# Looked-up tables padded to 1024 rows on 128 partitions, one transfer per phase, ids broadcast to 128 partitions, and two waits moved

**Profiler page.** One profiled execution on the slowest core, in us unless ns is written; L12 is line 12 of the kernel. 1 busy time (PEld: TensorE's weight loads), 2 busy tenths in 40 slices (PEclk: granted clock), 3 DMA queues, 4 the chain that ended last, 5 costly groups with the idle time before them and its releaser, 6 DMA issues.

```text
span 161.6 us, 2818 instructions; the slowest of 8 cores (153.7 to 161.6 us)
## 1 busy us (share of the span) xinstructions
PE 135.3 (84%) x964; PEld 75.0 (46%) x964; DVE 88.8 (55%) x125; ACT 18.9 (12%) x46; POOL 53.3 (33%) x56
## 2 busy tenths in 40 slices
PE   0009876198994999999999999899999999998894
PEld 0006453154641644545445645554564468453581
DVE  0019900991565268656877777668868560656100
ACT  0300311001100110101101001110010400120043
POOL 1575047200760064553234442514310230523000
PEclk9999999857999699999999999999999999999999
DMA  1755549830550336352461596001000000000000
GB/s 42 183 145 146 174 143 243 227 127 7 147 170 8 84 99 195 73 167 61 174 219 47 165 274 233 16 18 20 1 15 4 0 0 0 4 0 0 0 0 4
DMA packets 6713, 14.68 MB, mean 91 GB/s; under 512 B 1991, under 2 KB 2504, under 8 KB 6572
## 3 DMA queue, kind: packets, MB, share of 16 engines
q1 hardware_dynamic: 4642, 11.90, 23.9%
q0 software_dynamic: 1536, 1.58, 5.8%
q10 hardware_dynamic: 522, 1.03, 1.9%
HBM read 14.50 MB, written 0.00 MB: 90 GB/s over the span
## 4 chain that ended last, share of the span: by engine, by line
PE 71%; DMA 9%; issue 8%; DVE 6%; SPq 3%; another core or an unknown queue 1%; ACT 1%; DVEq 0%; ACTq 0%
PE t_ps L366 37%; PE z_ps L381 17%; DMA wanted<-lookup_ids_in 9%; PE e_ps L338 5%; DVE prod L445 3%; PE h_ps L389 2%; DVE k_sb L451 2%; PE t_ps L358 2%; PE e_ps L389 2%; PE t_ps L412 2%; PE h_ps L328 1%; SPq L287 1%; PE e_ps L328 1%; PE t_ps L418 1%
## 5 line engine op out<-in xcount | busy, mean ns | idle before, releaser
L445 DVE TENSOR_TENSOR prod<-t_ps,e_t 128x1024 f32<-128x1024 f32 x57 | 68.1, 1220 | 39.8 <-PE t_ps L366 36.4
L366 PE MATMUL t_ps<-e_t,k_sb 64*128 64x256 f32 x480 | 65.2, 403 | 7.7 <-DVE prod L445 5.2
L272 POOL DMA_INDIRECT stage<-table,idx x48 | 45.4, 947 | 70.6 <-PE t_ps L366 37.7
L366 PEld LDWEIGHTS t_ps<-e_t,k_sb 64*128 64x128 f32 x480 | 44.4, 191 | 35.3 <-issue 32.3
L381 PE MATMUL z_ps<-prod,sel 128*32 128x512 f32 x248 | 33.0, 604 | 0.6 <-DVE prod L445 0.5
L338 PE MATMUL e_ps<-prod,looked_in 125*64 125x256 f32 x64 | 10.0, 482 | 12.9 <-issue 12.2
L451 DVE TENSOR_SCALAR prod<-wanted,row_of 125x256 f32<-125x256 int32 x32 | 9.0, 357 | 11.4 <-DMA wanted<-lookup_ids_in 11.4
L280 POOL TENSOR_TENSOR prod<-t_sb,e_t 128x1024 f32<-128x1024 f32 x3 | 7.1, 2363 | 21.9 <-ACT t_sb L487 21.9
L338 PEld LDWEIGHTS e_ps<-prod,looked_in 125*64 125x64 f32 x64 | 6.4, 175 | 15.8 <-issue 15.0
L451 DVE TENSOR_SCALAR k_sb<-wanted,row_of 125x256 f32<-125x256 int32 x32 | 9.3, 354 | 7.8 <-issue 7.8
L338 PE MATMUL e_ps<-k_sb,looked_in 125*64 125x256 f32 x64 | 11.5, 492 | 2.1 <-DVE k_sb L451 1.3
(11 more groups left out here) (24 smaller groups left out, 29.6 us busy)
## 6 DMA issues: line engine op xcount, KB each, us to landing
w_sb<-w_in SPq DMA_DIRECT2D x1, 1024.0 KB
looked_in<-table ACTq DMA_DIRECT2D x4, 250.0 KB
wanted<-lookup_ids_in SPq DMA_DIRECT2D x4, 250.0 KB
looked_in<-table SPq DMA_DIRECT2D x4, 250.0 KB
k_sb<-k_in SPq DMA_DIRECT2D x1, 960.0 KB
k_sb<-k_in SPq DMA_DIRECT2D x1, 896.0 KB
k_sb<-k_in SPq DMA_DIRECT2D x1, 832.0 KB, 5.4
stage<-table,idx POOLq DMA_INDIRECT x48
```

The costliest lines, as they stand in the source:

```text
L272: pool.indirect_dma_start(stage[:, p, sub, field, :], None, tables[2 * p + field], bass.IndirectOffsetOnAxis(ap=idx[:, column:column + 1]. ...
L366: last = nc.tensor.matmul(t_ps[:, slot, 2 * a + b, :], k_sb[rows, col:col + 2 * DIM], e_t[rows, m, :], start=b == 0, stop=b == 1)
L445: nc.vector.tensor_tensor(by_pairs(prod_slot(i)), by_pairs(t_ps[:, i % T_SLOTS]), rows_of(i), ALU.mult).then_inc(items_multiplied, 1)
```

**Timings so far.**

| what | value |
| --- | --- |
| median time of 3 executions | 163.86 us (162.76 to 164.07) |
| profiled execution, own time | 163.16 us |
| profiled execution, span of the slowest core | 161.6 us |
| spans of the 8 cores | 153.7 to 161.6 us |
| TensorE busy | 135.3 us (84% of the span) |
| VectorE busy | 88.8 us (55%) |
| chain that ended last: TensorE | 71% |
| chain that ended last: DMA of the broadcast ids | 9% |
| granted TensorE clock from 28.1 to 40.5 us | 0.72 of full |

**Reference program.**

```python
e = stack([tbl_f[ids[:, f]] for f in range(32)], axis=1)   # 2048 x 32 x 64
row, col = triu_indices(32, k=1)                           # 496 pairs
z = einsum('bni,oni,bno->bn', e[:, row], kernel, e[:, col])
h = concatenate([z, dense_ctx], axis=1)                    # 2048 x 512
h = maximum(h @ W_top1 + b_top1, 0)
h = maximum(h @ W_top2 + b_top2, 0)
y = h @ W_top3
```

**Patch.** The tables of the four looked-up phases are padded with zero rows to 1024, and both tables of a phase lie in one array of 128 partitions x 2 fields x 8 rows x 64, loaded by one transfer. The ids, the row numbers and the one-hots take 128 partitions where they took 125. VectorE waits for the broadcasts of phases 4 and 6 just before the first one-hot of each, no longer for both ahead of item 0; by the schedule the first one-hot of phase 6 stands before item 3. ScalarE waits for the index list `idx` before it issues the tables of phases 0 and 2. GpSimd's gathers, the weights and the order on SyncE are as they were.

```diff
-LOOKUP_ROWS, LOOKUP_CHUNKS = 1000, 8
-LOOKUP_PARTITIONS = LOOKUP_ROWS // LOOKUP_CHUNKS
+LOOKUP_CHUNKS = 8
...
-        wanted = sb("wanted", [LOOKUP_PARTITIONS, len(LOOKUP_PHASES), 2, N], I32)
-        row_of = sb("row_of", [LOOKUP_PARTITIONS, LOOKUP_CHUNKS])
+        wanted = sb("wanted", [128, len(LOOKUP_PHASES), 2, N], I32)
+        row_of = sb("row_of", [128, LOOKUP_CHUNKS])
...
             engine.dma_start(wanted[:, n], lookup_ids[2 * n:2 * n + 2].unsqueeze(0).to_broadcast(
-                [LOOKUP_PARTITIONS, 2, N])).then_inc(wanted_loaded[n], 16)
+                [128, 2, N])).then_inc(wanted_loaded[n], 16)
 
         def load_tables(engine, n):
-            for field in range(2):
-                engine.dma_start(looked_in[:, n, field], tables[2 * LOOKUP_PHASES[n] + field].rearrange(
-                    "(p j) d -> p j d", j=LOOKUP_CHUNKS)).then_inc(lookups_loaded[n], 16)
+            engine.dma_start(looked_in[:, n], lookup_tables[n]).then_inc(lookups_loaded[n], 16)
...
-                pe.wait_ge(lookups_loaded[n], 2 * 16)
+                pe.wait_ge(lookups_loaded[n], 16)
...
-            for n in range(2, 4):
-                dve.wait_ge(wanted_loaded[n], 16)
             for i in range(ITEMS):
                 for n, j in one_hots_before(i):
+                    if j == 0:
+                        dve.wait_ge(wanted_loaded[n], 16)
                     one_hot_chunk(n, j)
...
+            act.wait_ge(idx_loaded, 16)
             load_tables(act, 0)
             load_tables(act, 1)
```

More of the change, by code:

```diff
@@ L144, in wait_multiplied, with dlrm_tower @@
         engine.wait_ge(vector_sem, by_vector(i))
-def dlrm_tower(nc, ids, lookup_ids, lookup_rows, tables, k_phases, k_tails, w1, b1, w2, b2, w3, dense,
+def dlrm_tower(nc, ids, lookup_ids, lookup_rows, tables, lookup_tables, k_phases, k_tails, w1, b1, w2, b2, w3, dense,
                sel_in, ident_in, y_out):
@@ L162, in dlrm_tower @@
         idx = sb("idx", [128, PHASES * 2 * SUBS], I32)
-        wanted = sb("wanted", [LOOKUP_PARTITIONS, len(LOOKUP_PHASES), 2, N], I32)
-        row_of = sb("row_of", [LOOKUP_PARTITIONS, LOOKUP_CHUNKS])
+        wanted = sb("wanted", [128, len(LOOKUP_PHASES), 2, N], I32)
+        row_of = sb("row_of", [128, LOOKUP_CHUNKS])
         stage = sb("stage", [128, PHASES, SUBS, 2, DIM])
-        looked_in = sb("looked_in", [LOOKUP_PARTITIONS, len(LOOKUP_PHASES), 2, LOOKUP_CHUNKS, DIM])
+        looked_in = sb("looked_in", [128, len(LOOKUP_PHASES), 2, LOOKUP_CHUNKS, DIM])
         e_t = sb("e_t", [128, PHASES, N])
@@ L171, in dlrm_tower @@
         prod = sb("prod", [128, PROD_SLOTS // 2, 4, 2, N])
-        one_hot = [prod[0:LOOKUP_PARTITIONS, 2 * n:2 * n + 2].rearrange("p a q j n -> p (a q j) n").rearrange(
+        one_hot = [prod[:, 2 * n:2 * n + 2].rearrange("p a q j n -> p (a q j) n").rearrange(
             "p (c f) n -> p c f n", f=2) for n in range(2)]
-        one_hot += [k_sb[0:LOOKUP_PARTITIONS, unit_col(m, 0):unit_col(m, 0) + LOOKUP_CHUNKS * 2 * N].rearrange(
+        one_hot += [k_sb[:, unit_col(m, 0):unit_col(m, 0) + LOOKUP_CHUNKS * 2 * N].rearrange(
             "p (c f n) -> p c f n", c=LOOKUP_CHUNKS, f=2) for m in (13, 10)]
@@ L545 @@
     wanted = give_split("lookup_ids_in", wanted.reshape(CORES, N, -1).transpose(0, 2, 1))
-    rows = np.arange(LOOKUP_ROWS, dtype=np.float32).reshape(LOOKUP_PARTITIONS, LOOKUP_CHUNKS)
+    rows = np.arange(128 * LOOKUP_CHUNKS, dtype=np.float32).reshape(128, LOOKUP_CHUNKS)
     rows = give("lookup_rows_in", rows)
@@ L550 @@
     dense = give_split("dense_in", dense.transpose(0, 3, 4, 2, 1))
-    tables = [give(f"table_{f}", np.asarray(inputs[f"tbl_{f}"])) for f in ORDER]
+    looked_up = [f for pair in LOOKUP_FIELDS.values() for f in pair]
+    tables = [None if f in looked_up else give(f"table_{f}", np.asarray(inputs[f"tbl_{f}"])) for f in ORDER]
+    lookup_tables = []
+    for p, pair in LOOKUP_FIELDS.items():
+        both = np.zeros((128, 2, LOOKUP_CHUNKS, DIM), np.float32)
+        for field, f in enumerate(pair):
+            table = np.asarray(inputs[f"tbl_{f}"]).reshape(-1, LOOKUP_CHUNKS, DIM)
+            both[:len(table), field] = table
+        lookup_tables.append(give(f"lookup_table_{p}", both))
     k = np.asarray(inputs["L0_rec_kernel"])
@@ L578 @@
     y = nc.dram_tensor("y_out", (1, N), F32, kind="ExternalOutput").ap()
-    dlrm_tower(nc, ids, wanted, rows, tables, k_phases, k_tails, w1, b1, w2, b2, w3, dense, sel, ident, y)
+    dlrm_tower(nc, ids, wanted, rows, tables, lookup_tables, k_phases, k_tails, w1, b1, w2, b2, w3, dense, sel, ident, y)
     in_maps = [{**repeated, **{name: a[core] for name, a in per_core.items()}} for core in range(CORES)]
```

**Predicted.** The prediction took the id broadcasts to bound the kernel's start. Item 0's 5.3 us and the clock's 2 us, with nothing for the first look-up, summed to about 7.3 us: 156.6 us, range 153.0 to 160.5 us.

**After the run.** Change in run time: -5.6%.

The changed kernel takes 155.02 us (median of 4, 154.34 to 155.28) against 163.97 us (median of 4, 162.76 to 164.96). The ratio is 0.944, with a 95% interval of 0.928 to 0.961, so it is faster by about 9 us. In the profiled execution the slowest core's span fell from 161.6 to 152.1 us; the eight cores spread over 146.2 to 152.1 us.

A forecast was written before the change was run, and what follows sets the result against it.

The forecast's parts named there:

- Item 0 multiplied when formed, 5.3 us: At the start, item 0 is multiplied as soon as formed, at 25.23 and not 30.50 us: 5.3 us gained.
- The clock, 2 us: Around 32 to 40 us TensorE's clock should not fall; phase-4 look-up takes 3.67 for 5.68 us: 2 us gained.
- The first look-up, nothing either way: At the first look-up, ids come sooner but tables are issued about 4 us later: counted as nothing.
- The case I gave for slower: First tables land at about 22 us, first two look-ups and item 0 move back 10 us: 168 us; slower, chance 0.05.
- Loads over 128 partitions land faster: At the start, fewer and larger transfers land faster, so the third and fourth broadcast are no longer waited for; no separate size.

**Why the prediction was right.**

**The main cause.** Before, VectorE waited ahead of item 0 for two broadcasts of ids, the second of which it needs only at item 3. That one landed at 28 to 29 us on six cores and at 33 us on two. So item 0, formed at 25.2 us on core 7, was multiplied at 30.4. TensorE, with two result slots, stood still behind it and came back at the lower clock: eight matmuls of an item took 2.08 us, for 1.14 earlier. VectorE's wait on core 0, where the trace names the broadcast, and on core 7, and TensorE's on core 7, in the kernel before:

```profile
27.95 2.31 DVE L451 TENSOR_SCALAR k_sb<-wanted,row_of 125x256 f32<-125x256 int32 x8 [7.49 <-DMA wanted<-lookup_ids_in]
...
28.16 2.34 DVE L451 TENSOR_SCALAR k_sb<-wanted,row_of 125x256 f32<-125x256 int32 x8 [7.78 <-issue]
...
31.89 2.08 PE L366 MATMUL t_ps<-e_t,k_sb 64*128 64x256 f32 x8 [4.34 <-DVE prod L445]
```

From there to the end TensorE is nearly always busy, so the loss stays. The kernel before shows this within one execution: on cores 2 and 3, where the broadcast landed 5 us later than on cores 0 and 1, item 0 was multiplied at 35.7 and 35.1 us for 30.2 and 30.4, and the spans were 160.2 and 159.7 us for 154.2 and 153.7. Moving the two waits, with every load as before, took the kernel from 164 to 154.5 us. Keeping all wide loads but making that one broadcast land at 30 us behind the old waits lost the whole gain again: 165.96 us, ratio 1.000 (0.991 to 1.009).

**Both halves of the change, one loss.** The prediction named the moved wait and the faster landing together, without saying that either is enough. The runs showed that: the moved waits alone gave 154.5 us, the new layout alone (wide and merged loads, waits in their old place) 154.2 us, both 155.0 us. They take away the same wait, so they do not add up. In the kernels that keep the old place of the wait, the time follows the landing of the broadcast:

| kernel with the waits ahead of item 0 | fourth broadcast in, us | item 0 multiplied, us | ratio of the time to before |
| --- | --- | --- | --- |
| before (core 7) | 28.1 | 30.4 | 1 |
| ids alone on 128 partitions (core 5) | 23.2 | 25.7 | 0.959 |
| all wide (core 7) | 21.9 | 24.2 | 0.946 |
| all wide, that broadcast issued late (core 3) | 30.1 | 32.4 | 1.000 |

Between the two columns lie 2.3 to 2.5 us of eight one-hots. All wide, it lands 0.3 us before TensorE begins to form item 0 (22.3 us), and item 0 is then multiplied 0.8 us after it was formed: landing sooner could not gain more than that there. The last row fits only roughly. Its broadcast came 2 us later than that of the first row; its median is 2.2 us above that of the kernel before, measured beside it, where the ratio says 1.000.

**Item 0 multiplied when formed, 5.3 us.** The forecast counted the time from the forming of item 0 to its multiplication as gained. Right. On core 7 it moved from 30.43 to 24.68 us, 5.75 us, of which about 0.7 us is an earlier first look-up.

**The clock, 2 us: the mis-sized term.** The forecast counted only what the phase-4 look-up, the one behind TensorE's pause, lost to the lower clock (5.68 for 3.67 us) and summed to 7.3 us; measured was 9 us. On core 7 the changed kernel led by 5.75 us at the multiplication of item 0, 8.3 us at the end of the phase-4 look-up, 8.3 us at the start of the phase-6 look-up, 9.0 us at its end and 10.9 us at the end of the span. On cores 0 and 1, which have no pause in the phase-6 look-up, the spans fell by 8.0 and 6.1 us. So of the 3.6 us that the sum lacks on core 7, 1.0 us lies up to the phase-6 look-up and 2.6 us in it and behind it. The rows by stretch show what was left out. They are busy times of TensorE, its weight loads, VectorE, ScalarE and GpSimd; then the granted clock (0.50 is 1.2 of 2.4 GHz), the DMA share and GB/s. First core 7 of the kernel before:

```profile
32.00:36.00 4.00, 4.00 (x18) 2.37 (x20) 4.00 (x10) 0.00 (x0) 0.00 (x0) 0.50 0.36 128
36.00:40.00 4.00, 3.62 (x24) 1.89 (x20) 1.05 (x4) 0.27 (x2) 0.00 (x0) 0.74 0.05 20
...
52.00:56.00 4.00, 4.00 (x24) 2.53 (x20) 0.48 (x2) 0.63 (x2) 0.00 (x0) 0.60 0.19 37
```

The same stretches of core 7 in the changed kernel:

```profile
32.00:36.00 4.00, 3.81 (x30) 2.33 (x32) 2.38 (x6) 0.83 (x3) 2.85 (x3) 1.00 0.53 148
36.00:40.00 4.00, 3.73 (x32) 1.73 (x29) 2.51 (x5) 0.00 (x0) 2.82 (x3) 1.00 0.67 172
...
52.00:56.00 4.00, 3.93 (x34) 2.13 (x32) 2.69 (x3) 0.00 (x0) 1.88 (x2) 1.00 0.43 140
```

Before, TensorE had stood idle for 4.3 us ahead of 31.9 us, and the clock fell. Over the three stretches that is at most 4 x 0.50 + 4 x 0.26 + 4 x 0.40 = 4.6 us of TensorE time, an estimate; with 5.75 us it makes 10.4, near the 10.9 us that core 7 gained (161.6 to 150.7 us). The part from 52 to 56 us follows a pause in the phase-6 look-up that the changed kernel has too. With the waits put back in the changed kernel, core 7 had 0.83 and 0.74 from 40 to 48 us after it. Of the four cores with that pause, two had a clock of about 0.6 from 52 to 56 us before (cores 6 and 7), and none a lowered clock from 40 to 56 us in the changed kernel. So that part of the gain is not shown to belong to the change, and may be chance.

**The first look-up, nothing either way.** Right. ScalarE issues the first tables 1.7 us later than before on core 7 (2.8 for 1.1 us), where the forecast had about 4, and its wait taken out of the changed kernel gave 154.8 us. The case I gave for slower, tables landing at 22 us, did not come near: the first look-up started at 9.8 to 12.1 us over the cores.

**Loads over 128 partitions land faster.** They land sooner, but the trip itself is not shorter, and here the forecast had the way wrong. With all loads wide and the waits in their old place, the fourth broadcast landed at 21.9 us on core 7, for 28.1. SyncE issued it at 8.3 us, for 16.9. From issue to landing that is 13.6 us, for 11.2 before; over the cores it is 10.1 to 14.0 us, for 11.2 to 15.8. With only the ids on 128 partitions it was issued at 11.6 to 13.0 us and took 10.8 to 12.2. So the gain is that SyncE came to it sooner. In the kernel before SyncE needed 7.30 us on core 7 to issue the two phase-4 tables ahead of it, with the ids alone wide 1.44 us for the same two loads, and with all wide 0.61 us for one. The kernel before:

```profile
6.79 7.30 SPq L252 DMA_DIRECT2D looked_in<-table  x2
...
16.88 0.58 SPq L247 DMA_DIRECT2D wanted<-lookup_ids_in  x1
```

All wide, with the waits in their old place:

```profile
6.33 0.61 SPq L251 DMA_DIRECT2D looked_in<-lookup_table  x1
...
8.31 0.66 SPq L247 DMA_DIRECT2D wanted<-lookup_ids_in  x1
```

Issued late, at 24.8 to 27.2 us behind the weights of phase 7, the same wide broadcast took 4.4 to 5.5 us, so by that half or more of the 11 us is not the transfer's own. Only the broadcasts differ between the kernel before and the one with the ids alone on 128 partitions, so their width brought SyncE on sooner; how narrow loads hold it up is not shown.

That a wide load uses more DMA engines fits the trace. ScalarE's queue carried 522 packets before and 290 after. By the packet sizes in the trace these are 4 x 125 of 2 KB and 21 of 4 bytes before, 2 x 128 of 4 KB and 33 of 4 bytes after, and one for the output each time. Take one 4-byte packet away for the output, and 20 over four loads are 5 each, 32 over two are 16 each. The Trainium skill, "DMA: Bandwidth & Descriptors", section "Why a DMA increments its semaphore by 16 and not by 1", says that such a transfer uses the largest number of DMA engines up to 16 that divides the slowest dimension of both its sides, and that each engine used adds one to the semaphore. For 125 that is 5 and for 128 it is 16, and this trace agrees.

**What to carry to other kernels.**

Look at what an in-order engine waits for against when it uses it: a wait that stood ahead of item 0 for what is needed at item 3 cost about 9 us here, and moving two lines gained all that the new layout did. When a change holds two cures, take each alone before crediting both; these two do not add up. Count a stall at its price with the clock that follows it, and give a DMA a partition count with a large divisor up to 16: with only the id broadcasts on 128 partitions for 125, the kernel took 156.4 us. When a load lands late, look first at when it was issued.

**What the runs showed of the hardware.**

The phase-6 look-up is 32 matmuls in one piece on cores 0 to 3, and broken up on cores 4 to 7, in the changed kernel as in the one before. Its row in the timeline of the changed kernel on core 0:

```profile
36.89 3.67 PE L336 MATMUL e_ps<-k_sb,looked_in 128*64 128x256 f32 x32
```

And its rows on core 7:

```profile
37.57 2.16 PE L336 MATMUL e_ps<-k_sb,looked_in 128*64 128x256 f32 x17
...
39.99 0.38 PE L336 MATMUL e_ps<-k_sb,looked_in 128*64 128x256 f32 x1 [0.27 <-issue]
...
41.46 1.02 PE L336 MATMUL e_ps<-k_sb,looked_in 128*64 128x256 f32 x6 [1.09 <-issue]
...
43.50 1.18 PE L336 MATMUL e_ps<-k_sb,looked_in 128*64 128x256 f32 x8 [1.02 <-DVE k_sb L449]
```

3.67 us on one, 7.1 us on the other (37.57 to 44.68). That is most of the 4.2 us by which the median span of cores 4 to 7 (150.9 us) exceeds that of cores 0 to 3 (146.7 us), and so it sets the metric. It is not a matter of the core numbers: with the new layout and the fourth broadcast issued late, which ran on another chip than the other experiments, the phase-6 look-up takes 3.67 us on cores 4 to 7 and 6.7 to 7.9 us, broken up, on cores 0 to 3. What holds the one half there stays open; no run tried it.
